# A head mixer whose product of probabilities and values runs as one wide matmul for four tokens over values spread in blocks

**Profiler page.** How to read it: one execution, slowest core, us unless ns; L and a number is a source line. 1 busy time by engine, 2 the same in 40 slices (tenths; PEclk the granted TensorE clock), 3 DMA queues, 4 the chain that set the end, 5 groups by cost and what they waited for, 6 DMA issues and landing times. The chain is left out here.

```text
span 2397.2 us, 36580 instructions
## 1 busy us (share of the span) xinstructions
PE 1997.1 (83%) x12491; PEld 1505.2 (63%) x12491; DVE 1421.8 (59%) x3331; ACT 1146.3 (48%) x3024; POOL 827.5 (35%) x692
## 2 busy tenths in 40 slices
PE   6899999999998699777775688767699999978992
PEld 5688878878876477322225465445478878756771
DVE  3344444444446562999996655444399998974135
ACT  3555655655666542755643301133166666662221
POOL 4533343343230142467660100010355555544202
PEclk9899999999999899698998788876899999988996
DMA  2100010010000410000001500004300000014385
GB/s 93 44 19 27 22 41 27 18 45 27 19 18 1 155 40 14 1 0 1 0 1 36 193 3 2 3 25 178 104 1 1 1 1 2 1 42 185 129 252 173
DMA packets 38699, 116.57 MB, mean 49 GB/s; under 512 B 5698, under 2 KB 6722, under 8 KB 34034
## 3 DMA queue, kind: packets, MB, share of 16 engines
q1 hardware_dynamic: 35956, 105.84, 12.8%
q0 software_dynamic: 2560, 8.39, 1.1%
HBM read 90.62 MB, written 23.59 MB: 48 GB/s over the span
## 5 line engine op out<-in xcount | busy, mean ns | idle before, releaser
L746 DVE TENSOR_TENSOR gqa_out_t_lo<-bank,gqa_out_t_hi 128x256 fp32r<-128x256 f32 x128 | 54.3, 425 | 306.4 <-ACT gqa_out_t_hi L648 306.4
L1262 PE MATMUL bank<-ssm_read_out,ident 128*128 128x512 f32 x256 | 157.4, 708 | 64.6 <-POOL ssm_read_out L1360 53.8
L1360 POOL TENSOR_TENSOR ssm_read_out<-ssm_state,ssm_c_row 128x512 f32<-128x512 f32 x128 | 167.1, 1306 | 96.0 <-DVE ssm_state L1461 92.3
L634 ACT ACTIVATE gqa_scores<-gqa_scores,gqa_denominators 128x128 f32<-128x128 f32 (+1 forms) x256 | 102.7, 448 | 145.9 <-DVE gqa_denominators L738 145.9
L264 PE MATMUL bank<-ident,branch 128*128 128x128 f32 x256 | 56.1, 401 | 126.5 <-ACT branch L239 126.2
L1461 DVE TENSOR_TENSOR_SCAN ssm_state<-ssm_decay,bank 128x512 f32<-128x512 f32 x128 | 155.4, 1214 | 2.2 <-ACT ssm_decay L1344 1.6
L405 POOL TENSOR_TENSOR gqa_q_sq<-gqa_q_t 128x512 f32<-128x512 f32 x64 | 66.5, 1040 | 249.4 <-ACT gqa_q_t L603 246.7
L2358 POOL TENSOR_TENSOR mla_queries_t<-mla_queries_t,mla_rotated 64x256 f32<-64x256 f32 x128 | 92.6, 724 | 167.2 <-DVE mla_rotated L2403 167.2
L1262 PEld LDWEIGHTS bank<-ssm_read_out,ident 128*128 128x128 f32 x256 | 45.7, 211 | 140.6 <-POOL ssm_read_out L1360 116.1
L264 PEld LDWEIGHTS bank<-ident,branch 128*128 128x128 f32 x256 | 48.0, 212 | 135.0 <-ACT branch L239 124.2
L2272 PE MATMUL bank<-mla_w_value_out,mla_out_t 128*128 128x512 f32 x256 | 130.8, 594 | 0.0
(11 more groups left out here) (429 smaller groups left out, 6407.7 us busy)
## 6 DMA issues: line engine op xcount, KB each, us to landing
gqa_weights<-in_Wqkv SPq DMA_DIRECT2D x8, 1536.0 KB, 6.7
gqa_weights<-in_Wo SPq DMA_DIRECT2D x8, 1024.0 KB, 4.8
moe_experts<-in_w SPq DMA_DIRECT2D x16, 512.0 KB, 10.9
moe_by_slot<-mix_zero SPq DMA_DIRECT2D x31, 256.0 KB, 7.7
moe_tile_rows<-moe_by_slot SPq DMA_DIRECT2D x31, 256.0 KB, 3.7
moe_tile_down<-in_down SPq DMA_DIRECT2D x31, 256.0 KB, 3.2
moe_results<-moe_tile_out SPq DMA_DIRECT2D x31, 256.0 KB, 3.5
mla_w_out<-in_w_out SPq DMA_DIRECT2D x4, 1024.0 KB, 6.4
```

Of the source, the lines that this page charges most:

```text
L634: ins = nc.scalar.activation(p, p, ACT.Copy, scale=den[:, u % 3, i:i + 1])
L1262: nc.tensor.matmul(bank[Y + i][:], ident[:], hc[:, u % READS, :], start=(n == 0), stop=(n == STATES - 1)).then_inc(S["y_mm"], 1)
L1360: nc.gpsimd.tensor_tensor(hc[:, u % READS, :], hs[:, u % SCANS, :], c_row[:, (u // 2) % CS, :], ALU.mult).then_inc(S["read"], 1)
```

**Starting point.**

| what | value |
|---|---|
| time, median of 3 | 2400.26 us (2399.46 to 2406.18) |
| profiled execution: its time, its span | 2399.01 us, 2397.2 us |
| TensorE matmul (PE) busy over the span | 1997.1 us (83%) |
| VectorE (DVE), ScalarE (ACT), GpSimd (POOL) busy | 1421.8, 1146.3, 827.5 us |
| the mixer's first instruction, its last matmul | 1339.06 us, 1556.57 us |
| mix matmuls (line 1681), records in all tiles | 2048, first at 1388.8, last at 1541.0 us |
| granted TensorE clock, 1425 to 1450 us | 0.86 of full speed |
| PE, DVE, ACT, POOL busy, 1425 to 1450 us | 20.51, 14.80, 2.03, 0.00 us |

**Computes.**

```python
q = (x @ Wq.T + bq).reshape(B, S, H, D)      # H = 32 heads, D = 16
k = (x @ Wk.T + bk).reshape(B, S, H, D)
v = (x @ Wv.T + bv).reshape(B, S, H, D)
scores = jnp.einsum('bshd,bsgd->bshg', q, k) * inv_sqrt_d
scores = jnp.where(scores > THRESH, scores, -jnp.inf)
attn = jax.nn.softmax(scores, axis=-1)
out = jnp.einsum('bshg,bsgd->bshd', attn, v).reshape(B, S, Hd)
return out @ Wo.T + bo
```

**Modification.** The values of a tile go into a tile of zeros, spread so that the 32 heads of token j of a quadruple lie on partitions 32j to 32j+31 and in columns 16j to 16j+15. One matmul with all 128 partitions contracting then gives the outputs of four tokens: its stationary operand is 128x32 (32 columns of the turned probabilities), its moving one 128x64. So a tile has 32 mix matmuls, not 128. The four groups of partitions of v are turned in four instructions. Since the division can no longer follow the product by partition, the probabilities are multiplied by the reciprocal sums ahead of the turn, on GpSimd; VectorE's scaling of the output goes. The output arrives with its tokens in another order, which ScalarE's copy of the transposed output puts right. VectorE's order becomes shift(t), heads(t+1), mask(t), take_out(t-1), turn_probs(t). Wo takes the place of the projection weights' staging tile, is loaded after the last split of them, and is waited for in round 3.

```diff
@@ -1597,26 +1597,26 @@
             return ctx.enter_context(nc.sbuf_tensor(f"mix_{name}", shape, dt))
 
         w, w_hi, w_lo = early.tensors
-        wo = sb("w_out", [P, KC, C])
-
+        wo = w
         bias = sb("bias", [Q + 1, 4, C])
         bias_r = sb("bias_hi_and_lo", [Q + 1, 4, C], FP32R)
         one = sb("ones", [Q + 1, P], FP32R)
         q_h = sb("q_heads", [P, 2, Q, D])
         k_h = sb("k_heads", [P, 2, PAIRS, 2, 2, D])
-        v_h = sb("v_heads", [P, 2, Q, D])
+        J, NQ = 4, Q // 4
+        v_h = sb("v_heads", [P, 2, Q, J, D])
         q_d = sb("q_channels", [P, 2, PAIRS, H])
         k_d = sb("k_channels", [P, 2, PAIRS, 2, H])
         top = sb("top", [P, 2, Q])
         ex = sb("exps", [P, 2, Q, H])
         den = sb("denominators", [P, 2, Q])
         pr = sb("probs_t", [P, 2, Q, H])
-        o_h = sb("out_heads", [P, 2, Q, D])
+
         o = sb("out", [P, 2, H, D])
         o_t = sb("out_t", [P, 2, KC, P])
         S = {n: chip.layer_sem(ctx, "mix_" + n) for n in (
             "bias", "bias_hi", "bias_lo", "wo", "ready", "zeroed", "q_mm", "k_mm", "v_mm", "heads", "channels", "s_mm",
-            "top", "shifted", "exped", "masked", "sum", "probs_t", "o_mm", "scaled", "o", "o_tr", "o_t", "y_mm", "y",
+            "top", "shifted", "exped", "masked", "sum", "normalised", "probs_t", "o_mm", "o", "o_tr", "o_t", "y_mm", "y",
             "zero")}
         zero = sb("zero", [P, C])
         S.update(early.sems)
@@ -1630,6 +1630,7 @@
                 sp.dma_start(bias[r:r + 1], d["bias4"]).then_inc(S["bias"], 16)
             sp.wait_ge(S["w_lo"], 2)
             sp.dma_start(w[:], d["Wqkv4"][:, 2]).then_inc(S["w"], 16)
+            sp.wait_ge(S["w_lo"], 3)
             sp.dma_start(wo[:], d["Wo4"]).then_inc(S["wo"], 16)
             sp.wait_ge(S["zero"], 1)
             for s in range(SLOT_TILES):
@@ -1640,7 +1641,12 @@
         def _(pool):
             nc.gpsimd.memset(one[:].bitcast(FP32), 1.0).then_inc(S["ready"], 1)
             nc.gpsimd.memset(k_h[:], 0.0).then_inc(S["ready"], 1)
+            nc.gpsimd.memset(v_h[:], 0.0).then_inc(S["ready"], 1)
             nc.gpsimd.memset(zero[:], 0.0).then_inc(S["zero"], 1)
+            for t in range(NT):
+                pool.wait_ge(S["sum"], 2 * t + 2)
+                nc.gpsimd.tensor_tensor(ex[:, t % 2], ex[:, t % 2], den[:, t % 2, :].unsqueeze(2).to_broadcast([P, Q, H]),
+                                        ALU.mult).then_inc(S["normalised"], 1)
 
         @block.tensor
         def _(pe):
@@ -1674,12 +1680,11 @@
             def mix(t):
                 pe.wait_ge(S["probs_t"], t + 1)
                 if t:
-                    pe.wait_ge(S["scaled"], t)
+                    pe.wait_ge(S["o"], t)
                 for n in range(Q):
-                    for j in range(4):
-                        r = slice(Q * j, Q * (j + 1))
-                        ins = nc.tensor.matmul(bank[5][r, n * D:(n + 1) * D], pr[r, t % 2, n, :],
-                                               v_h[r, t % 2, n, :], start=True, stop=True)
+                    i, at = divmod(n, NQ)
+                    ins = nc.tensor.matmul(bank[5][Q * i:Q * (i + 1), at * J * D:(at + 1) * J * D], pr[:, t % 2, n, :],
+                                           v_h[:, t % 2, n].rearrange("p j d -> p (j d)"), start=True, stop=True)
                 ins.then_inc(S["o_mm"], 1)
 
             def output(t):
@@ -1703,8 +1708,9 @@
 
             pe.wait_ge(S["ready"], 2)
             project(0)
-            pe.wait_ge(S["wo"], 16)
             for t in range(NT + 3):
+                if t == 3:
+                    pe.wait_ge(S["wo"], 16)
                 if t + 1 < NT:
                     project(t + 1)
                 if t < NT:
@@ -1734,7 +1740,9 @@
                     act.wait_ge(S["o_tr"], t - 1)
                     if t >= 4:
                         act.wait_ge(S["y_mm"], t - 3)
-                    nc.scalar.activation(o_t[:, t % 2], bank[6][:].rearrange("p (k m) -> p k m", k=KC),
+
+                    nc.scalar.activation(o_t[:, t % 2].rearrange("p k (j i n) -> p k j i n", j=J, i=J),
+                                         bank[6][:].rearrange("p (k i n j) -> p k j i n", k=KC, i=J, j=J),
                                          ACT.Copy).then_inc(S["o_t"], 1)
                 if t >= 3:
                     act.wait_ge(S["y_mm"], t - 2)
@@ -1750,7 +1758,7 @@
                 nc.vector.transpose(q_h[:, t % 2].rearrange("p n d -> p d n"),
                                     bank[0][:].rearrange("p (h d) -> p d h", d=D)).then_inc(S["heads"], 1)
                 dve.wait_ge(S["k_mm"], t + 1)
-                dve.wait_ge(S["ready"], 2)
+                dve.wait_ge(S["ready"], 3)
 
                 k_out = k_h[:, t % 2].rearrange("p n a b d -> p n (a b) d")[:, :, 0:4:3, :]
                 nc.vector.transpose(k_out.rearrange("p n e d -> p d n e"),
@@ -1758,8 +1766,11 @@
                 dve.wait_ge(S["v_mm"], t + 1)
                 if t >= 2:
                     dve.wait_ge(S["o_mm"], t - 1)
-                nc.vector.transpose(v_h[:, t % 2].rearrange("p n d -> p d n"),
-                                    bank[2][:].rearrange("p (h d) -> p d h", d=D)).then_inc(S["heads"], 1)
+                for j in range(J):
+                    r = slice(Q * j, Q * (j + 1))
+                    ins = nc.vector.transpose(v_h[r, t % 2, :, j].rearrange("p n d -> p d n"),
+                                              bank[2][r].rearrange("p (h d) -> p d h", d=D))
+                ins.then_inc(S["heads"], 1)
                 dve.wait_ge(S["heads"], 3 * t + 2)
                 if t >= 2:
                     dve.wait_ge(S["s_mm"], t - 1)
@@ -1797,24 +1808,20 @@
                 nc.vector.tensor_reduce(den[:, t % 2, :], ex[:, t % 2], AX, ALU.add).then_inc(S["sum"], 1)
                 dve.wait_ge(S["sum"], 2 * t + 1)
                 nc.vector.reciprocal(den[:, t % 2, :], den[:, t % 2, :]).then_inc(S["sum"], 1)
+
+            def turn_probs(t):
+                dve.wait_ge(S["normalised"], t + 1)
                 if t >= 2:
                     dve.wait_ge(S["o_mm"], t - 1)
                 nc.vector.transpose(pr[:, t % 2].rearrange("p n h -> p (n h)"),
                                     ex[:, t % 2].rearrange("p n h -> p (n h)")).then_inc(S["probs_t"], 1)
 
-            def normalise(t):
+            def take_out(t):
                 dve.wait_ge(S["o_mm"], t + 1)
-                dve.wait_ge(S["sum"], 2 * t + 2)
-                if t >= 2:
-                    dve.wait_ge(S["o"], t - 1)
-                nc.vector.tensor_tensor(o_h[:, t % 2], bank[5][:].rearrange("p (n d) -> p n d", d=D),
-                                        den[:, t % 2, :].unsqueeze(2).to_broadcast([P, Q, D]),
-                                        ALU.mult).then_inc(S["scaled"], 1)
-                dve.wait_ge(S["scaled"], t + 1)
                 if t >= 2:
                     dve.wait_ge(S["o_tr"], t - 1)
                 nc.vector.transpose(o[:, t % 2].rearrange("p h d -> p d h"),
-                                    o_h[:, t % 2].rearrange("p n d -> p d n")).then_inc(S["o"], 1)
+                                    bank[5][:].rearrange("p (m d) -> p d m", d=D)).then_inc(S["o"], 1)
 
             nc.vector.memset(bias_r[:].bitcast(FP32), 0.0).then_inc(S["zeroed"], 1)
             dve.wait_ge(S["bias_hi"], 2)
@@ -1826,14 +1833,16 @@
                     S["w_lo"], 1)
             heads(0)
             for t in range(NT + 1):
+                if t < NT:
+                    shift(t)
                 if t + 1 < NT:
                     heads(t + 1)
                 if t < NT:
-                    shift(t)
+                    mask(t)
                 if t >= 1:
-                    normalise(t - 1)
+                    take_out(t - 1)
                 if t < NT:
-                    mask(t)
+                    turn_probs(t)
             for t in range(NT):
                 branch_stats(chip, dve, t, S["y"], t + 1)
```

**Forecast.** The prediction took TensorE to bound the mixer. Its terms, 24 us from the shorter mix plus 3 us from the clock less 7 us given back, summed to 20 us, so 2380 us, range 2370 to 2393.

**Outcome.** Faster: a run takes 1.1% less time than it did.

The changed kernel took 2376.27 us (median of five runs, 2371.69 to 2377.56), against 2400.05 us for the kernel before on the same chip. The ratio is 0.9892, with a 95% interval from 0.9881 to 0.9903, so it is faster by 1.1%. The profiled execution has a span of 2374.5 us where it was 2397.2.

The account below looks back on a forecast made before the run.

Parts of the forecast that it names:

- Where TensorE is the bound: Mixer round: TensorE goes from projection to result with no wait for another engine, so the mix's cost is on the path.
- The length of the new mix: Mix of one round: 64 records at 62 ns, 4.0 us against 7.6 us; about 24 us saved over eight tiles.
- the gaps would go with the instructions: Mix of a round: gaps of 1.74 and 2.75 us put down to issue go with a quarter of the mix's instructions.
- The clock: Result's eight records, 4.59 us: if a denser TensorE keeps its clock, another 3 us may come.
- What is given back: New costs on VectorE, GpSimd and in the first round's projection wait: together 7 us lost.
- the projection waited 3.6 us for q: First round: next projection waits for two maxima, two subtractions and the turn of q, about 3.6 us.
- For the turned probabilities: Rounds with a short TensorE side, the second and the last: 1 to 2 us of new wait.
- GpSimd's multiply: Chain to the turned probabilities: multiply twice the size of one of 1306 ns adds 2.6 us.
- The four turns of v: VectorE: four instructions of about 1.05 us instead of one, 3.2 us more a round, staying hidden.
- the slack: VectorE in a round: some 10 us of slack in 25, enough to hide the longer turn of v.
- The strongest way to the other side: Longer VectorE and GpSimd chain ends after TensorE's side; each round waits 4 us, for 2412 us; slower had chance 0.06.
- The sum: Whole kernel: 24 + 3 - 7 = 20 us gained, so 2380 us.

**Why the prediction was right, and which terms were mis-sized.**

**The cause of the gain.** The change made the kernel faster because it took away idle time on TensorE, which bounds the mixer, and with it the low clock behind that idle time; the mix matmuls themselves got longer, not shorter. Over the mixer the gaps put down to issue ahead of mix matmuls fell from 26.0 us to none, while the busy time of these matmuls went from 23.3 to 27.2 us. The result, the projections and the output's transposes, whose work is unchanged, fell by 9.0, 3.8 and 2.5 us, 15.3 us together. New waits for q and for the turned probabilities came to 7.4 us. That is 26.0 - 3.9 + 15.3 - 7.4 = 30 us by the terms of TensorE, 28.7 us by the mixer's length, and 23.8 us by the medians; the rest of the program took 6 us more in the profiled execution of after than in that of before.

**Where TensorE is the bound.** The prediction said that a round of TensorE ran without waiting for another engine and that the mix's length was therefore all on the path. That held for the full rounds of the kernel before. After the change it held for three of the four, and TensorE was busy for all 25 us of a window in the middle of the mixer; the first full round waited 1.0 us for the probabilities. The last scores waited for the mask, 3.7 us before and 4.2 us after.

**The length of the new mix.** The prediction took 62 ns a record from a matmul with a 128x64 stationary operand and the same 64 columns, so 4.0 us a round. It measured 48.6 ns and 3.1 us. The term was 24 us for eight tiles, from the 7.6 us of one round; but the old mix was shorter in some rounds (4.6 us in two of them), and from first to last record it fell from about 49 to 27 us, 22 us. Two errors, a nearest row that was too wide and one round taken for all, nearly cancelled; that this term came out close is luck.

**That the gaps would go with the instructions.** The prediction expected this from a quarter of the mix's instructions. They went, but the count alone doesn't do it. With three of four of the old 32x16 matmuls simply left out, as many instructions a round as after the change, 5.7 us in four gaps remained. What a gap waits for is the transfer of TensorE's next instructions: each of the kernel before's 14 gaps in the mixer, 26.9 us in all, 26.0 of them ahead of mix matmuls, ends 1.2 to 1.5 us after a packet of 16,384 bytes of instructions has landed, and between two gaps lie 128 pairs of weight load and matmul or close to a whole multiple of them. In a run of short matmuls these packets started 3.4 to 3.9 us apart, while 128 score pairs take 1.9 us and 128 old mix pairs 1.25 us, so TensorE was ahead of its instructions. Wide mix pairs take 48.6 ns, and a block of 65 scores and 63 of them lasts 0.9 + 3.1 = 4.0 us. In the two rounds with a shorter such block, the wait for the probabilities, about 1 us, falls inside it. In the first tile's round a block of 120 scores and 8 wide pairs, some 2.1 us, left no gap either: behind the long projections a packet of instructions had landed at 1394.2 us, before the scores began at 1395.0 us. The blocks of the changed kernel are reckoned from rows, and the wide pairs' share in this wasn't tried by itself. The Trainium skill, page "Runtime: NRT & Kernel Launch", section "Instruction fetch mechanics", says that instructions come in blocks of 16 KiB, 256 instructions, of which the next is fetched while the present one runs. The stretches of 128 pairs between gaps agree, and so does the profile's instruction queue: 102 packets, 1.67 MB in all, before and 90, 1.47 MB in all, after, 12 packets fewer for 3,072 instructions fewer on TensorE (1,536 pairs). The same section of the Trainium skill calls the cost of crossing from one block to the next "mostly hidden"; in this stretch of small matmuls it was not, with gaps of up to 2.75 us.

**That fewer, wider matmuls count, not the full height.** With each wide matmul issued as four of 16 columns, all of them contracting over 128 partitions, the mix took 7.9 us a round again, with 0.2 us of gaps in all, and the kernel 2421.4 us, slower than before the change (ratio 1.0069, 1.0052 to 1.0086). A full-height pair costs 31 ns even for 16 columns; the gain needs the 64 columns that block-spread values allow.

**The clock.** The prediction allowed 3 us for a denser TensorE; it was 15 us, the term most mis-sized. It had counted only the result, and too little of that: it fell by 9.0 us, since the 4.6 us were those of one round and most others took 5.0 to 6.4 us. That idle time alone lowers the clock was shown in the changed kernel: with TensorE made to wait 5.3 us behind the mix, the same eight records of the result took 5.38 us, not 3.60, and the transposes 1.11 us, not 0.66. The Trainium skill, page "TensorE: Matmul & The Clock Gate", part "The HAM clock gate", says that the gate has only two states, half and full. The trace of that run agrees: the granted clock was 0.50 of full speed in 2.7 us inside the slow result and 1.00 in the 5 us behind it. The clock of 0.86 in a window of before is then a mean of the two.

**What is given back.** The prediction's 7 us were 7.4 us of waits. In the first round the projection waited 3.6 us for q, as forecast to the tenth, and 0.5 us more in the second round, which was not forecast. For the turned probabilities 1 to 2 us were estimated in each of two rounds; there were four waits of 0.3 to 1.1 us, 3.4 us together. GpSimd's multiply took 1.92 us, not 2.6: twice the size of the row taken for it cost 1.5 times as much. The four turns of v took 4.3 us a round and stayed hidden in the new order of VectorE's steps. With the old order the changed kernel took 2385.5 us, 9 us more, with 11.6 us of waits for probabilities and 9.2 us for the mask; the old order with a single turn of v was not run, so how much of this is due to the four turns stays open. The prediction credited the slack, not the order. In the kernel before TensorE waited only 3.7 us for VectorE once the rounds ran, so the order alone had little to win there; it was not tried.

**The strongest way to the other side** was a chain over VectorE and GpSimd that outlasts TensorE's side in every round, for 2412 us. It didn't come: no wait for the probabilities was longer than 1.1 us, and three of the four full rounds had none. In one of these the probabilities were turned by 1466.6 us where TensorE's scores ended at 1469.4 us, 2.8 us of slack.

**The sum.** 24 + 3 - 7 = 20 us stood against 28.7 us in the mixer and 23.8 us by the medians. The time, 2376.3 us, lies 4 us below the forecast. By terms: the mix with its gaps gave 22 us for the 24, the clock 15 us for the 3, and the waits took 7.4 us for the 7. The low clock was right in kind and a fifth of its size.

**What stays open.** That idle time is merely moved if the cause is not removed showed when the old mix was put behind the result: 10 us of gaps went, the low clock moved from the result to the projections (126.6 to 134.1 us), two waits grew, and the kernel stayed where it was (ratio 0.9992, 0.9983 to 1.0002). What asks for a packet of instructions, and how far ahead, no run here tells: in a run of short matmuls one was there at a time, and behind large ones more, so that once 256 old mix pairs ran in 2.33 us with no gap. Why the layers ahead of the mixer took 4.3 us more in the profiled execution wasn't looked into.

**What to carry to other kernels.**

When a row of small matmuls shows idle time put down to issue, count the records between the gaps and look when the instruction queue's packets landed: stretches of the same number, each begun shortly after a landing, mean that instructions arrive too slowly, and the remedy is more work for each instruction, even if the array then works longer. Price the idle time twice, once for itself and once for the clock of the large matmuls that follow. Before moving work to the other engines, lay out their order of a round against TensorE's: here the same instructions in another order cost 9 us.

**What the hardware showed beyond the expected.**

- TensorE's instructions ran out in stretches of 128 pairs of weight load and matmul; from the start of one such stretch to the start of the next passed 3.5 to 4.0 us in the rounds shown.
- All 27 gaps of TensorE put down to issue in the mixer, in four programs, ended 1.2 to 1.5 us after a packet of 16,384 bytes on the instruction queue had landed; such a packet took 0.9 to 1.4 us.
- A pair with a 128x32 stationary operand took 31 ns for 16 moving float32 columns and 48.6 ns for 64; a pair with a 32x32 operand in a corner, 16 columns and four corners side by side, 9.8 ns (1.25 us for 128 in the kernel before).
- A turn of 32x32 blocks took VectorE 1063 ns for 32 partitions of 512 elements and 1054 ns for 128 partitions: at this shape it cost by the elements of one partition, so splitting it into four by partitions cost four times as much (4.3 us against 1.05 us a tile).
